# Values of two heads in 64-column array tiles, row sums by POOL and a product with ones, in a fused attention and expert kernel

**Trace summary.** The page is one execution under the profiler, slowest core; times in us unless marked ns, Lnnn a source line. Parts: engine busy times, 40 slices in busy tenths (PEclk is TensorE's granted clock), DMA queues, the critical chain, the costliest instruction groups (busy, mean ns, idle before and its releaser), DMA issues.

```text
span 240.5 us, 3465 instructions; the slowest of 8 cores (238.5 to 240.5 us)
## 1 busy us (share of the span) xinstructions
PE 218.7 (91%) x1150; PEld 176.4 (73%) x1150; DVE 173.0 (72%) x429; ACT 101.9 (42%) x239; POOL 69.9 (29%) x59
## 2 busy tenths in 40 slices
PE   0399679999999999999999999999999899989993
PEld 0256576788688958896789678976896589568972
DVE  1987996878986757993799378937896679665234
ACT  2167332637415371538153806282526252806310
POOL 4010060166103901291119201931084109400000
PEclk9999995999999999999999999999999999999999
DMA  5999900757202372235322582055208300000001
GB/s 157 268 323 319 250 34 24 186 129 256 68 3 64 90 188 90 68 85 160 121 68 34 123 211 72 12 165 188 65 3 234 82 3 1 0 0 3 1 0 44
DMA packets 12274, 25.20 MB, mean 105 GB/s; under 512 B 1472, under 2 KB 6880, under 8 KB 12256
## 3 DMA queue, kind: packets, MB, share of 16 engines
q1 hardware_dynamic: 12112, 24.91, 36.3%
q10 hardware_dynamic: 144, 0.07, 0.2%
HBM read 24.67 MB, written 0.29 MB: 104 GB/s over the span
## 4 chain that ended last, share of the span: by engine, by line
PE 74%; DVE 13%; ACT 5%; issue 4%; DMA 2%; SPq 0%; DVEq 0%
PE ps_gu L431 16%; PE ps_s L365 12%; PE ps_v L379 11%; PE ps_y L441 7%; PE ps_m L337 5%; PE ps_s L370 3%; PE ps_y L418 3%; PE ps_m L411 3%; DVE qf L755 2%; PE ps_m L291 2%; DMA routing<-in_xk 2%; PE ps_gu L273 2%; DVE ksin L717 2%; DVE kcos L718 2%; PE ps_m L346 1%
## 5 line engine op out<-in xcount | busy, mean ns | idle before, releaser
L431 PE MATMUL ps_gu<-xown,raw 128*128 128x256 f32 x192 | 47.4, 391 | 0.6 <-DVE hf L808 0.5
L365 PE MATMUL ps_s<-qf,kf 128*128 128x256 f32 (+7 forms) x256 | 42.8, 305 | 0.0
L431 PEld LDWEIGHTS ps_gu<-xown,raw 128*128 128x128 f32 x192 | 37.2, 196 | 6.8 <-issue 1.6
L940 POOL TENSOR_TENSOR kf<-kcos,ksin 64x512 f32<-64x512 f32 x30 | 39.6, 1320 | 3.3
L771 DVE CUSTOM_DVE_ANT_0 ps_m<-ps_m,dmask 128x512 f32<-128x512 f32 x48 | 32.5, 711 | 10.6 <-PE ps_m L337 10.0
L936 POOL TENSOR_TENSOR ksin<-ksin,sink 128x512 f32<-128x512 f32 x15 | 19.6, 1307 | 66.7 <-DVE ksin L717 66.1
L365 PEld LDWEIGHTS ps_s<-qf,kf 128*128 128x128 f32 x256 | 37.3, 191 | 1.3
L379 PE MATMUL ps_v<-prob,vst 128*128 128x128 f32 (+7 forms) x120 | 35.1, 407 | 0.0
L337 PE MATMUL ps_m<-khi,qhi 128*128 128x512 f32 x48 | 25.8, 573 | 4.3 <-ACT bfold L563 2.3
L594 ACT ACTIVATE prob<-ps_s 128x512 f32<-128x512 f32 (+2 forms) x40 | 21.7, 550 | 13.8 <-PE ps_s L370 13.6
L928 POOL TENSOR_TENSOR rope_lo<-raw_a,rope_hi 128x384 fp32r<-128x384 f32 x8 | 8.0, 999 | 66.5 <-ACT rope_hi L553 66.5
(11 more groups left out here) (130 smaller groups left out, 306.6 us busy)
## 6 DMA issues: line engine op xcount, KB each, us to landing
raw<-in_e SPq DMA_DIRECT2D x24, 384.0 KB, 4.7
raw_a<-in_a SPq DMA_DIRECT2D x8, 512.0 KB, 7.3
raw_b<-in_b SPq DMA_DIRECT2D x8, 480.0 KB, 6.6
routing<-wT_scratch SPq DMA_DIRECT2D x4, 192.0 KB, 4.3
routing<-wT_scratch SPq DMA_DIRECT2D x12, 64.0 KB, 4.3
routing<-wT_scratch SPq DMA_DIRECT2D x8, 96.0 KB, 4.1
routing<-in_xk SPq DMA_DIRECT2D x2, 256.0 KB, 4.2
routing<-in_xk SPq DMA_DIRECT2D x1, 512.0 KB, 7.5
```

Of the source, the lines that this page charges most:

```text
L365: nc.tensor.matmul(ps_s[U % 2][:, at:at + w], kf[b][:, e, keys_of], qf[b][:, e, own], start=at == 0, stop=False, skip_group_check=True)
L431: mm = nc.tensor.matmul(ps_gu[:, at:at + QN], raw[s][:, w], xown[:, k, :], start=k == 0, stop=k == 1, skip_group_check=True)
L940: nc.gpsimd.tensor_tensor(kf[n % 2][HALF[e], e, cols], kcos[HALF[e], cols], ksin[HALF[e], cols], ALU.add).then_inc(k_sum, 1)
```

**Timings so far.**

- Time, median of 3 runs: 242.21 us (lowest 242.07)
- The profiled execution's own time: 242.28 us
- Its span, slowest core: 240.5 us (cores 238.5 to 240.5)
- PE matmuls busy: 218.7 us, 91%, 1150 instructions
- DVE busy: 173.0 us, 72%
- ACT busy: 101.9 us, 42%
- POOL busy: 69.9 us, 29%
- Chain that ended last: PE 74%, DVE 13%, ACT 5%, issue 4%

**Computes.**

```text
The layer norm of x feeds a causal attention with low-rank projections and rotary positions, and a routed expert layer; both are added to x.
```

```python
x = L0_attn_x                                   # (2, 1024, 256)
xn = _layernorm(x)
x = x + attention(xn) + experts(xn)

def attention(x):                               # H = 16 heads, D = DN + DR = 128 + 64
    q_latent = x @ wq_down                      # rank 192
    kv_latent = x @ wkv_down                    # rank 64
    q_c, q_r = q_latent @ wq_nope, q_latent @ wq_rope      # per head 128 and 64
    k_c, k_r = kv_latent @ wk_nope, kv_latent @ wk_rope
    v = kv_latent @ wv_up                       # per head 192
    q = concat(q_c, rope(q_r)); k = concat(k_c, rope(k_r))
    scores = einsum('bthd,bshd->bhts', q, k) / D ** 0.5    # causal
    probs = softmax(where(causal, scores, min))
    return einsum('bhts,bshd->bthd', probs, v) @ wo

def experts(x):                                 # 32 experts, 8 of them per token, inner size 96
    masked_w = top 8 of x @ gate_w.T, softmax over them, 0 elsewhere
    h = silu(x @ w_gate_proj) * (x @ w_up_proj) * masked_w
    return sum over the experts of h @ w_down_proj
```

**Change tried.** The two heads of a pair get a matmul each for the values: 64 stationary columns (`vst` is now 64 wide), head 0 into partitions 0 to 63 and head 1 into 64 to 127 of the first 256 columns of `ps_v`. The ones leave `vst`. POOL adds the probabilities of the key tiles up into `psum` as they come from ACT (`add_probabilities`), and one product of `ones` with `psum` per head (`add_sums`) gives the sums in the other 256 columns; it stands after `down(b)`. `scale_values` works on 128 partitions by 256 columns, with one multiplication in place of two. On PE `keys(n)` goes ahead of `project_out(p - 1)`, `fold_b` after the first two maxima, the values in one run without maxima between them, the other maxima around `gate_up(c)`, and `fold_a` ahead of `turn_maxima`; `SIDE`, ACT and DVE follow. ACT's exponentials of the next pair now also wait for POOL's additions.

```diff
@@ -64,7 +64,7 @@
...
-SIDE = ["FA", "KR0", "KR1", "QR", "QL", "FB"] + [f"MX{u}" for u in range(NMAX)] + ["MT"]
+SIDE = ["KR0", "KR1", "QR", "QL", "MX0", "MX1", "FB", "MX2", "MX3", "MX4", "MX5", "FA", "MT"]
@@ -101,7 +101,8 @@
...
         xown = sb("xown", [P, 2, QN])
-        qlat_hi, qlat_lo, vst = sb("qlat_hi", [P, 2, QN], F32R), sb("qlat_lo", [P, QN], F32R), sb("vst", [P, KT, P])
+        qlat_hi, qlat_lo, vst = sb("qlat_hi", [P, 2, QN], F32R), sb("qlat_lo", [P, QN], F32R), sb("vst", [P, KT, KVR])
+        ones, psum = sb("ones", [P, KVR]), sb("psum", [P, 2, QN])
         kvst = sb("kvst", [P, T], F32R)
@@ -123,7 +124,7 @@
...
         wl_flat = wl[:, :, :].rearrange("p k n -> p (k n)")
-        lsum, lrec = wl_flat[0:64, 0:2 * QN], wl_flat[0:64, 2 * QN:2 * QN + 2 * QN // 32]
+        lsum, lrec = wl_flat[:, 0:QN], wl_flat[:, QN:QN + QN // 32]
         lwide = lsum
@@ -154,6 +155,7 @@
...
         mx_ready, max_done, nm_done, mt_ready, mrow_done = sem("mx_ready"), sem("max_done"), sem("nm_done"), sem("mt_ready"), sem("mrow_done")
+        added, sums_done = sem("added"), sem("sums_done")
         st_ready, exp_done, val_done, l_step, on_done, out_done = sem("st_ready"), sem("exp_done"), sem("val_done"), sem("l_step"), sem("on_done"), sem("out_done")
@@ -163,15 +165,16 @@
...
-            k = SIDE.index(name)
-            bank_of = ps_m[(len(SIDE) * n + k) % 3]
-            m, before = (n, SIDE[k - 3]) if k >= 3 else (n - 1, SIDE[k - 3])
-            if before == "FB" and m == 0:
-                before = "KR1"
-            if m < 0 or n == PAIRS:
-                return bank_of, None
-            return bank_of, {"FA": (fa_low, m + 1), "KR0": (k_in, 4 * m + 2), "KR1": (k_in, 4 * m + 4), "QR": (q_in, 2 * m + 2), "QL": (ql_full, 2 * m + 2),
-                             "FB": (fb_taken, m), "MT": (mrow_done, KT * (m + 1))}.get(before) or (max_done, NMAX * m + int(before[2:]) + 1)
+            k, group = SIDE.index(name), n - (name == "FA")
+            place = len(SIDE) * group + k
+            m, at = divmod(place - 3, len(SIDE))
+            if SIDE[at] == "FB" and m == 0:
+                m, at = divmod(place - 6, len(SIDE))
+            before = SIDE[at]
+            if n == PAIRS or (m < 0 and (m, before) != (-1, "FA")):
+                return ps_m[place % 3], None
+            return ps_m[place % 3], {"FA": (fa_low, m + 2), "KR0": (k_in, 4 * m + 2), "KR1": (k_in, 4 * m + 4), "QR": (q_in, 2 * m + 2), "QL": (ql_full, 2 * m + 2),
+                                     "FB": (fb_taken, m), "MT": (mrow_done, KT * (m + 1))}.get(before) or (max_done, NMAX * m + int(before[2:]) + 1)
@@ -369,36 +372,41 @@
...
-            def add_values(p, kt, ps, low, high, start, stop):
+            def add_values(p, kt, ps, low, high, start):
                 U = NU * p + next(u for u, unit in enumerate(UNITS) if kt in unit)
-                both = lambda ap: ap.rearrange("p (e q) -> p e q", e=2)
-                of_tile = lambda buffer: both(buffer[:, KOFF[kt]:KOFF[kt] + WIDE[kt]])[:, :, low - STEP * kt:high - STEP * kt]
-                to = both(ps[:, :])[:, :, low:high]
                 pe.wait_ge(exp_done, U + 1)
-                return nc.tensor.matmul(to, vst[:, kt, :], of_tile(prob), start=start, stop=stop, skip_group_check=True)
-
-            def values(p, i):
-                kt = PACK_ORDER[i]
-                if i == 0:
-                    ge(pe, on_done, 2 * p)
-                    if p == 0:
-                        pe.wait_ge(taken, 3)
-                        pe.wait_ge(filled, 2)
-                mm = add_values(p, kt, ps_v, STEP * kt, QN, i == 0, i == KT - 1)
-                if i == KT - 1:
-                    mm.then_inc(val_done, 1)
+                for e in range(2):
+                    at = KOFF[kt] + e * WIDE[kt] // 2 - STEP * kt
+                    mm = nc.tensor.matmul(ps[HALF[e], low:high], vst[:, kt, :], prob[:, at + low:at + high], start=start, stop=True, skip_group_check=True)
+                return mm
+
+            def add_sums(p, ps, low, high):
+
+                pe.wait_ge(added, KT * (p + 1))
+                for e in range(2):
+                    mm = nc.tensor.matmul(ps[HALF[e], QN + low:QN + high], ones[:, :], psum[:, e, low:high], start=False, stop=True, skip_group_check=True)
+                mm.then_inc(sums_done, 1)
+
+            def values(p):
+                ge(pe, on_done, p)
+                if p == 0:
+                    pe.wait_ge(taken, 3)
+                    pe.wait_ge(filled, 2)
+                for kt in PACK_ORDER:
+                    mm = add_values(p, kt, ps_v, STEP * kt, QN, kt == PACK_ORDER[0])
+                mm.then_inc(val_done, 1)
...
                 if t == 0:
-                    pe.wait_ge(on_done, 2 * p)
+                    pe.wait_ge(on_done, p)
                 else:
...
                 for kt in seen:
-                    mm = add_values(p, kt, LAST_V[t], max(STEP * kt, t * P), (t + 1) * P, kt == seen[0], kt == seen[-1])
-                mm.then_inc(val_done, 1)
+                    add_values(p, kt, LAST_V[t], max(STEP * kt, t * P), (t + 1) * P, kt == seen[0])
+                add_sums(p, LAST_V[t], t * P, (t + 1) * P)
@@ -412,7 +420,7 @@
...
             def project_out(p, tiles=range(QT)):
-                pe.wait_ge(on_done, 2 * p + 2 + (2 if p == PAIRS - 1 and tiles[-1] else 0))
+                pe.wait_ge(on_done, p + 1 + (1 if p == PAIRS - 1 and tiles[-1] else 0))
                 pe.wait_ge(fb_taken, p + 1)
@@ -479,9 +487,9 @@
...
                 if p > 0:
-                    project_out(p - 1)
                     if more:
                         keys(n)
+                    project_out(p - 1)
                     gate_up(a)
@@ -500,24 +508,24 @@
...
                 down(a)
-                fold_b(p)
                 if more:
...
                         maxima(n, u)
-
-                    gate_after = 1 if b is not None and p > 0 else KT - 1
-                    for i in range(KT):
-                        values(p, i)
-                        if i < 4:
-                            maxima(n, 2 + i)
-                        if i == gate_after:
-                            gate_up(c)
+                    fold_b(p)
+                    values(p)
+                    for u in range(2, 4):
+                        maxima(n, u)
+                    gate_up(c)
+                    for u in range(4, NMAX):
+                        maxima(n, u)
                     if b is not None:
                         down(b)
-                    turn_maxima(n)
+                    add_sums(p, ps_v, 0, QN)
                     if n + 1 < PAIRS:
                         fold_a(n + 1)
+                    turn_maxima(n)
                 else:
+                    fold_b(p)
                     last_values(0)
@@ -591,6 +599,7 @@
...
                 ge(act, val_done, p)
+                ge(act, added, KT * p)
                 nc.scalar.activation(prob[:, UOFF[u]:UOFF[u] + UWIDE[u]], ps_s[U % 2][:, 0:UWIDE[u]], ACT.Exp).then_inc(exp_done, 1)
@@ -631,7 +640,7 @@
...
             act.wait_ge(latent_ready, 5)
-            nc.scalar.activation(vst[:, :, HALF[0]], ps_v[:, :].rearrange("p (t m) -> p t m", t=KT), ACT.Copy).then_inc(taken, 1)
+            nc.scalar.activation(vst[:, :, :], ps_v[:, :].rearrange("p (t m) -> p t m", t=KT), ACT.Copy).then_inc(taken, 1)
             rope_weights_hi(1)
@@ -662,10 +671,10 @@
...
                     half_tanh(c)
-                if more:
-                    take_maxima(n)
                 if n + 1 < PAIRS:
                     take_fold_a(n + 1)
+                if more:
+                    take_maxima(n)
@@ -777,19 +786,16 @@
...
-                both = lambda buffer: buffer.rearrange("p (e q) -> p e q", e=2)[:, :, first:end]
-                blocks = lrec.rearrange("p (e b) -> p e b", e=2)[:, :, first // 32:end // 32]
-                dve.wait_ge(val_done, step + 1)
-                nc.vector.transpose(both(lsum), both(ps[HALF[1], :])).then_inc(l_step, 1)
+                blocks = lrec[:, first // 32:end // 32]
+                dve.wait_ge(sums_done, step + 1)
+                nc.vector.transpose(lsum[:, first:end], ps[:, QN + first:QN + end]).then_inc(l_step, 1)
                 dve.wait_ge(l_step, 3 * step + 1)
-                nc.vector.reciprocal(blocks, lsum.rearrange("p (e b n) -> p e b n", e=2, n=32)[:, :, first // 32:end // 32, 0]).then_inc(l_step, 1)
+                nc.vector.reciprocal(blocks, lsum.rearrange("p (b n) -> p b n", n=32)[:, first // 32:end // 32, 0]).then_inc(l_step, 1)
                 dve.wait_ge(l_step, 3 * step + 2)
-                nc.vector.transpose(both(lwide), blocks.rearrange("p e (b o) -> p e b o", o=1).broadcast_to([64, 2, (end - first) // 32, 32])).then_inc(l_step, 1)
+                nc.vector.transpose(lwide[:, first:end], blocks.rearrange("p (b o) -> p b o", o=1).broadcast_to([P, (end - first) // 32, 32])).then_inc(l_step, 1)
                 dve.wait_ge(l_step, 3 * step + 3)
```

(35 more changed lines are left out.)

**Effect.** Change in run time: +2.1%.

The changed kernel took 247.15 us (median of 4 runs, 245.94 to 248.20) against 242.14 us of the kernel before: a ratio of 1.021, 95% interval 1.014 to 1.028. It is slower, by 1.4 to 2.8%. The prediction was 231.5 us. One execution of the kernel before, at 274.09 us, fell in a slower state that this program has now and then, and the ratio leaves it out.

The account below looks back on a forecast made before the run. The prediction took PE to bound the kernel: 1.25 us less per pair for values and sums plus 0.2 us of gaps, 10 us over seven pairs, and about 1 us at the end, giving 231.5 us, between 226.5 and 238.

Parts of the forecast that it names:

- what PE drops is gained as long as no new wait takes its place: In a pair: PE is busy 24.79 of 24.80 us, POOL has 8.90 us of work, so less PE work shortens the pair.
- a gain of 0.2 us per pair from closed gaps: Before a maximum: the values in one run drop part of the 0.81 us gap, counted as 0.2 us.
- two halves of the array run side by side: Values' product on PE: 64-column tiles take 2.2 us, plus 0.45 us for sums, against about 3.9 us before.
- 1.45: Gain per pair: 1.25 us less for values and sums on PE, plus 0.2 us from the gap before a maximum.
- PE bounds the pair: In a pair of 24.80 us PE is busy 24.79 us, so PE sets the kernel's time where the change acts.
- POOL's additions: On POOL: 1792 columns add some 4.7 us per pair, about 14 of 23 us, done before the late sums need them.
- hold DVE by about 1 us per pair: DVE operations on SBUF: more POOL work holds up more of them, about 1 us per pair, mostly off the path.
- The rival that the prediction named: POOL's additions delay maxima and scores about 1.5 us per pair, 244 us or more; chance of over 2% slower 0.06.
- the 1 us forecast: At the shorter end of the kernel: fewer columns and one scaling for two gain about 1 us.

**Why the prediction was wrong.**

The prediction forecast 231.5 us, 11 us under the kernel before; the changed kernel took 247.15 us, 5 us over it.

**The main cause is the place of one product.** The fold of the output weights was moved from before the next pair's first two maxima to behind them, and its side bank with it. With that fold alone put back first, and everything else of the change kept, the kernel took 238.33 us: 8.8 us less than the changed kernel, and 1.8% (1.5 to 2.2%) under the kernel before. With the bank of the very first fold changed as well it took 236.33 us. By stretches, the median of the eight cores fell by 2.6 us in pairs 1 to 4 together, by 2.4 us each in pairs 5 and 6, by 1.7 us in pair 0 and by 1.4 us at the start, the least certain; these medians add up to more than the time of the slowest core fell. The traces show three ways in which the moved fold costs. No run parts them, since the fold was always moved with its bank: that the place and the bank together are the cause is measured, and the shares are read from traces.

First, its bank. Three side banks go round, and the order sets which read a product waits for. In the changed kernel the third maximum's product takes the bank of the first maximum, which DVE begins to read only some 17.6 us into the pair, in both kernels; with the fold first it takes the fold's bank, which ACT has emptied. The timeline of the changed kernel, core 2, in a pair that began at 127.59 us:

```profile
142.18 1.08 PE L419 MATMUL ps_m<-raw_b 96*64 96x256 f32 x8
...
143.10 2.20 PE L381 MATMUL ps_v<-prob,vst 128*64 128x256 f32 x32
...
145.14 0.69 DVE L780 CUSTOM_DVE_ANT_0 ps_m<-ps_m,dmask 128x512 f32<-128x512 f32 x1
...
146.00 0.19 PEld L340 LDWEIGHTS ps_m<-khi,qhi 128*128 128x128 f32 x1 [0.90 <-issue]
146.03 1.05 PE L340 MATMUL ps_m<-khi,qhi 128*128 128x512 f32 x2 [0.74 <-DVE nm L780]
```

And the kernel with the fold first and the first bank changed, core 1, in a pair that began at 119.70 us:

```profile
133.67 1.08 PE L423 MATMUL ps_m<-raw_b 96*64 96x256 f32 x8
...
134.68 0.74 PE L344 MATMUL ps_m<-khi,qhi 128*128 128x512 f32 x2
...
135.35 2.25 PE L385 MATMUL ps_v<-prob,vst 128*64 128x256 f32 x32
...
137.27 0.69 DVE L783 CUSTOM_DVE_ANT_0 ps_m<-ps_m,dmask 128x512 f32<-128x512 f32 x1
...
137.52 1.05 PE L344 MATMUL ps_m<-khi,qhi 128*128 128x512 f32 x2
```

The third maximum's product starts 18.44 us into the pair in the first, with 0.74 us of waiting for DVE, and 17.82 us in the second, without. That 0.62 us is the whole difference of the pairs 1 to 4, 24.44 us against 23.81 us.

Second, the fold no longer fills a wait. In pairs 5 and 6, which have one expert tile less, the maxima wait for the rounded keys of ACT. The wait is not the additions' doing: with them cut it measured 1.61 and 2.20 us on core 2. The changed kernel in pair 6, core 2:

```profile
215.12 0.81 PE L340 MATMUL ps_m<-khi,qhi 128*128 128x512 f32 x2 [2.23 <-ACT khi L577]
...
215.86 1.97 PE L419 MATMUL ps_m<-raw_b 96*64 96x256 f32 x8
...
217.62 2.90 PE L381 MATMUL ps_v<-prob,vst 128*64 128x256 f32 x32
```

With only the fold first, the same place on core 3:

```profile
206.46 1.08 PE L419 MATMUL ps_m<-raw_b 96*64 96x256 f32 x8
...
208.74 0.73 PE L340 MATMUL ps_m<-khi,qhi 128*128 128x512 f32 x2 [1.20 <-ACT khi L576]
```

The fold runs during the wait, and 1.20 us of it are left.

Third, the clock. Behind the wait of 2.23 us the fold took 1.97 us where it takes 1.08, and the values 2.90 us where they take 2.20: the granted clock was 0.50 from 216.0 to 218.5 us, that is 1.2 GHz and not 2.4. In pair 5 the maxima waited 1.61 us on cores 2 and 4 alike:

```profile
190.39 0.73 PE L340 MATMUL ps_m<-khi,qhi 128*128 128x512 f32 x2 [1.61 <-ACT khi L577]
```

```profile
187.98 0.73 PE L340 MATMUL ps_m<-khi,qhi 128*128 128x512 f32 x2 [1.61 <-ACT khi L577]
```

On core 2 the grant over the pair was 0.93 and it took 24.12 us, on core 4 it was 1.00 and it took 22.44 us. So a dip costs 1.7 us here. Pair 0 shows the same two sorts, 28.9 and 27.2 us on four cores each, behind a wait of some 2.5 us on both. The Trainium skill, in "TensorE: Matmul & The Clock Gate", A second HAM failure mode: psum-queue depth-cycling, tells of a kernel whose small idle times between groups of products made the clock go back and forth between its two levels; here the clock fell behind single waits of 1.6 to 2.5 us in a pair and rose again within it; that it is the same mechanism no run shows. With the fold first the dips of pairs 5 and 6 are gone, and these pairs take 21.7 and 22.3 us.

**The step that failed** is the sum's treatment of the order. The prediction said that what PE drops is gained as long as no new wait takes its place, and entered the reordering as a gain of 0.2 us per pair from closed gaps. That 0.2 us had nothing to come from: the 0.81 us of idle time from which it was read is that of the weight loads, while a product of 1.02 us was still running, and PE itself was busy for 24.79 of the pair's 24.80 us. The reordering brought new waits, and they were the larger term: 8.8 us for the fold, and about 2 us for the start. At the start a key product now takes the bank of the first fold, and waits until DVE has read it. The changed kernel, core 2, then the kernel before, core 1:

```profile
23.23 0.40 PE L306 MATMUL ps_m<-kvst,rope_lo 128*128 128x512 f32 x1
25.26 0.76 PE L305 MATMUL ps_m<-kvst,rope_hi 128*128 128x512 f32 x1 [1.63 <-DVE fold_lo L747]
...
26.25 3.62 PE L262 MATMUL ps_s<-xqT,wl 128*128 128x256 f32 x8
```

```profile
23.13 0.47 PE L302 MATMUL ps_m<-kvst,rope_hi 128*128 128x512 f32 x1
...
23.67 1.89 PE L259 MATMUL ps_s<-xqT,wl 128*128 128x256 f32 x8
```

The wait is 1.63 or 1.64 us on all eight cores. On cores 2, 5 and 7 the products behind it ran at the half clock, on core 2 3.62 us for what takes 1.89; on the other five they took 1.89 us. The starts of the eight cores vary by 2 to 4.5 us within one execution, so the share of this wait, by the two kernels' medians 2.0 us, is the least certain of these numbers.

**That two halves of the array run side by side was right.** The values took 2.20 us, as estimated, where the 128-column products in one run took 4.26 us. What the sum left out is the emptying of the array between products on the whole of it and products on its halves, about 0.15 us a time by an estimate from the run with the old order, below. With the fold first a pair has more such changes than before. Pairs 1 to 4 then gained 1.0 us each where the prediction had 1.45: 0.2 us of this are the gaps that were not there, and the rest is that PE's busy time fell from 24.79 to 23.75 us and not by 1.25 us; that the changes are all of this rest was not tested. With the array tiles and POOL's sums put into the old order of maxima and values, the kernel took 257.16 us: there the gain of the halves goes into these changes (0.85 us per maximum and key tile, before 0.83; if two products of 160 columns side by side save the 0.27 us of one instruction of 320, that is about 0.15 us per change), the third and fourth maximum wait 0.7 us in all for ACT and DVE, and three dips of the clock add up to 11 us on the worst core. With the new order put into the kernel before, without tiles, it took 260.73 us. The prediction priced the two halves of the change apart, as small terms that add; they do not add.

**Even with both pieces of the order mended** the kernel took 236.33 us, 4.8 us above the forecast. That PE bounds the pair held in pairs 1 to 4; elsewhere other work set the length once PE had less to do. With the fold first, PE had 1.0 us less to do in pair 6 than before (20.24 us after 21.21), but waited 1.2 us for ACT's keys, and the pair fell by only 0.2 us. In pair 0 it had 1.0 us less to do (24.69 after 25.64), but the pair grew by 0.7 us, as the maxima waited 1.46 us for DVE's copies.

**POOL's additions** had nearly the right size and in part a wrong place. POOL's busy time rose by 5.2 us in a middle pair, from 8.90 to 14.11 us, where the prediction had 4.7 us, and the late sums did not wait for them in the middle pairs. The prediction said that they would hold DVE by about 1 us per pair, mostly off the path, and read this from DVE's 64x256 additions of 1232 ns; these did not change, with a mean of 1230 ns in the changed kernel and also with POOL's additions cut. Cut to 4 columns each, the additions gave back 3.9 us in the changed kernel and 1.8 us with the order mended. With the order mended 1.5 us of it are in pair 0 and 0.2 us in each of pairs 1 to 4. In the changed kernel it was 2.6 us in pair 0 and 0.2 us in each of pairs 1 to 4; pair 5 was 1.6 us shorter and pair 6 0.8 us longer, with the same waits for keys as before. The clock did that: in pair 5 the granted clock stayed at 1.00 on all eight cores, where it had fallen on six, and in pair 6 it fell for longer on four. In pair 0 DVE copies the latent rows beside them and the first maxima wait for the copies. The changed kernel, core 2:

```profile
63.83 1.50 DVE L868 COPY kf<-kf 64x1024 f32<-64x1024 f32 x1
...
67.71 0.70 PE L340 MATMUL ps_m<-khi,qhi 128*128 128x512 f32 x2 [2.47 <-DVE kf L868]
```

With the additions cut, core 5:

```profile
64.12 0.69 DVE L868 COPY kf<-kf 64x1024 f32<-64x1024 f32 x1
...
66.40 0.70 PE L340 MATMUL ps_m<-khi,qhi 128*128 128x512 f32 x2 [0.76 <-DVE kf L868]
```

One copy falls from 1.50 to 0.69 us and the wait from 2.47 to 0.76 us. In the first trace POOL had been at an addition from 63.50 to 64.77 us, and the copy ended 0.56 us behind that. The Trainium skill names the mechanism in "SBUF — State Buffer", Who interferes with whom: a copy of DVE can run in a mode that takes a pair of ports it shares with POOL, and whichever of the two engines' instructions comes first then keeps the other out until it is done. The copy's length beside the addition and without it agrees with this.

**The rival that the prediction named,** POOL holding DVE and the key rotation for 1.5 us per pair and 244 us, had the side of the outcome and a smaller part in it: without most of the additions the kernel still took 243.23 us, no faster than before and 12 us above the forecast, while with all of them and the fold first it took 238.33 us.

**The end** gained more than the 1 us forecast: 2.1 us in pair 7 and behind it.

**What to carry to other kernels.**

Price a reordering as a term of its own, beside the work it goes with: for each moved product say which wait it used to fill and which read its buffer now waits for. Where buffers go round, a moved name shifts the owners of all that follow. Put products on parts of the array in one run, but keep a filler for the wait that follows or precedes it, since an idle stretch costs its length and, on some cores, the half clock behind it.

**What the runs showed of the hardware.**

- At a change between products on 128 columns and on 64-column tiles the weight loads sat idle for 0.23 to 0.39 us. With a 512-column product between the tiles, that cancelled the halved time of a 160-column tile (0.85 us from one 512-column product to the next, before 0.83 us).
- Waits of 1.6 us (pair 5) and 2.5 us (pair 0) were followed by the half clock on some cores and not on others in the same execution, and one of 2.2 us (pair 6) on all eight. The dip cost 1.7 us in pair 5. In the run with the old order three dips made up 11 us of the 12.6 us between the spans of two cores, 243.2 and 255.8 us.
- DVE's float32 copies of 64x1024 within SBUF took 0.69 us with POOL's additions cut and up to 1.50 us beside them; DVE's operation on `ps_gu`, which reads PSUM, kept its time (417 ns against 420 ns).
